# A hybrid convolution and attention kernel on one core: seeds in column groups, a stride-2 layer by image pairs, and two steps begun by halves

## The chip, the core and the metric

The kernel runs on one core of a Trainium2 chip. A core has a matrix engine (TensorE, PE in the profile, with its weight loads as PEld), three engines for element work (VectorE or DVE, ScalarE or ACT, GpSimd or POOL), a SyncE (SP) that issues DMAs, and 16 DMA engines between the chip's memory and its own. Each engine works through its own instructions in order and waits for others on semaphores. The metric is the time of one execution in microseconds (us); less is better.

## The reference

The input is four images of 32 channels with 16x16 pixels. They pass through an attention over pixels, a small U-net of 3x3 convolutions, an attention over channels of 32 with a mixture of 16 experts, and a last attention with a router over 8 experts. What the change touches:

```python
x = _L0_conv_ref(x, ...)                    # attention over the 256 pixels, plus x
x = x + _L1_conv_ref(_gn(x), ...)           # _gn: each channel of each image normalised

def basic_block(x, w1, w2, stride=1, ds=None):
    out = relu(conv3(x, w1, stride) * BN_S)
    out = conv3(out, w2, 1) * BN_S
    identity = conv1x1(x, ds, stride) * BN_S if ds is not None else x
    return relu(out + identity)
# blocks e0b0, e0b1 at 16x16; e1b0 (stride 2), e1b1 at 8x8; e2b0 (stride 2), e2b1 at 4x4
# then two deconvolutions back to 16x16, each with a skip from an earlier map

t = t + _L2_attn_ref(_ln_t(t)); t = t + _L2_ffn_ref(_ln_t(t), ...)
t = t + _L3_attn_ref(_ln_t(t)); t = t + _L3_ffn_ref(_ln_t(t), ...)
# both attentions: softmax(n n^T) n over 256 tokens of each image, then a residual
```

## The kernel before

Everything is held in the core's own memory and computed in float32; the four images of 32 channels fill 128 partitions. The program is written engine by engine, each list in its final order, and waits only on named semaphores.

**Normalisation and layout.** x1 is the result of the first attention, 128 partitions (image, channel) by 256 pixels. As soon as it is there SP issues 16 small DMAs (L308) that copy it into x1_cols, a layout in which the partitions are (column group, channel) and the four images stand side by side; cols_in counts their landing. Meanwhile VectorE normalises x1 into x1n (L391), 16 matmuls with the identity turn x1n into the same column layout in PSUM (gn_mm), and VectorE (partitions 0 to 63) and ScalarE (64 to 127) copy that into the map "gn", once in place and once moved by two columns (L397, L606).

**Convolutions.** A layer is one list of matmuls for each unit: a unit is a pair of images at 16x16, and all four images at 8x8 and 4x4. For each of three rows of the filter there are four matmuls, one for each group of 32 output partitions (a column group of the array), all reading 128 partitions. The second layer of a block adds its residual first: the seed, one matmul of 128x128 with a scaled identity (ident_bn) at stride 1, or four matmuls with the weights "ds" behind a stride-2 layer. A unit's output goes through VectorE (L405 in place, L407 moved) and ScalarE (L614, L616); conv_dve, moved_dve, conv_act and moved_act count these, and the next layer's unit waits for them. The first 8x8 layer, e1b0c1, has stride 2: it is one unit of four images and starts when both pairs of e0b1c2 are there. Every matmul is recorded at L690, the line of the helper `mm`.

**What stands on VectorE between two layers.** Behind its part of e1b0c1, VectorE makes base, the last skip of the U-net, in four operations (L418) that read x1_cols and so wait for all 16 copies (L415); its part of the next layer, e1b0c2, stands behind them.

**Attention over channels.** Two times: scores of each image, exponentials on ScalarE (image 0 in two halves, images 1 and 2 whole, image 3 in two parts), row sums den on VectorE (L470), values on TensorE, two transposes, a residual. `keep_warm(n)` puts n matmuls on constants into TensorE's list; nobody reads their result.

Of the kernel before, what the change touches and what calls it, by code (L numbers as in the profile page):

```python
# [6 lines left out]
ALU = mybir.AluOpType  # L7
ACT = mybir.ActivationFunctionType
AX = mybir.AxisListType
# [3 lines left out]
B, C, H, W = 4, 32, 16, 16  # L13
P = B * C
N = H * W
HALF = N // 128
# [18 lines left out]
J = 4  # L35
# [34 lines left out]
EG = E1 // QUADS  # L70

WARM_UPS, SOFTMAX_WARM_UPS, IMAGE_WARM_UPS, X1_WARM_UPS, X1N_WARM_UPS, CONV_WARM_UPS = 7, 2, 1, 3, 6, 1
LN_WARM_UPS = 3, 6, 7, 6
TOP_WARM_UPS, HOP_WARM_UPS, OUT_WARM_UPS, ATT_WARM_UPS, GATE_WARM_UPS, GATE_T_WARM_UPS = 5, 1, 1, 2, 5, 1
SMALL_WARM_UPS = 1
CONSTS = 3

# [1 line left out]
def build(nc, first, attn_vo, conv_w, gate_w, gate_b, w1, b1, w2, b2, router_w, router_b, expert_w, out):  # L79
    with ExitStack() as ctx:  # L80
# [147 lines left out]
        def inner(name, size, part=slice(0, P)):  # L228
            return maps[name][part, 0, :, 1:size + 1, 0:size // J]
# [10 lines left out]
        def conv_done(name, u=None):  # L240
            return max(n for n, (c, v) in enumerate(UNITS, 1) if c == name and u in (None, v))
# [17 lines left out]
        def rows(b):  # L259
            return slice(C * b, C * b + C)  # L260
# [76 lines left out]
        def _(dve):  # L337
# [50 lines left out]
            dve.bn_aggr(meanvar[:], stats[:]).then_inc(gn_stats, 1)  # L388
            dve.wait_ge(gn_stats, 1)
            dve.wait_ge(gn_rstd, 1)  # L390
            dve.tensor_scalar(x1n[:], x1[:], meanvar[:, 0:1], rstd[:, 0:1], ALU.subtract, ALU.mult).then_inc(x1n_ready, 1)  # L391

            dve.wait_ge(pads_ready, len(maps))
            for u, sl in enumerate(PAIRS):
# [69 lines left out]
                return [a[:, B * h:B * h + B] for h in range(HALF)]  # L464

            def attention(i, src, dst, ready):
                for b in range(B):
                    dve.wait_ge(att_probs, PARTS * i + (b + 2 if b < B - 1 else PARTS))
                    steps[0] += 1
                    dve.tensor_reduce(den[:, :, b], probs[:, b], AX.X, ALU.add).then_inc(dve_step, 1)  # L470
                dve.wait_ge(dve_step, steps[0])
                link(dve.reciprocal(rden_t[:], den[:]))
                steps[0] += HALF
                for h in range(HALF):
                    dve.wait_ge(att_turned, HALF * i + h + 1)
                    dve.tensor_tensor(mix[:, h], half(att_turned_bank[i][h][:, 0:128]), spread(rden_t[:, h]), ALU.mult).then_inc(dve_step, 1)
                for h in range(HALF):
                    dve.wait_ge(dve_step, steps[0] - HALF + h + 1)
                    dve.tensor_tensor(dst[:, B * h:B * h + B], mix[:, h], src[:, B * h:B * h + B], ALU.add).then_inc(ready, 1)
# [208 lines left out]
        def _(pe):  # L688
            def mm(o, w, r, start=True, stop=True):
                return pe.matmul(o, w, r, start=start, stop=stop, skip_group_check=True)  # L690
# [59 lines left out]

            keep_warm(X1_WARM_UPS)

            def by_column(to, a, b):
                for j in range(J):
                    last = mm(to[rows(j)], ident[:, rows(b)], a[:, S * j:S * j + S])
                return last

            keep_warm(X1N_WARM_UPS)
            pe.wait_ge(x1n_ready, 1)
            for b in range(B):  # L760
                last = by_column(gn_bank[b // 2][:, S * (b % 2):S * (b % 2) + S], x1n, b)
                if b % 2:
                    last.then_inc(gn_mm, 1)
            keep_warm(CONV_WARM_UPS)
            pe.wait_ge(bn_ready, 1)

# [10 lines left out]
            def conv(i, u):  # L777
# [9 lines left out]

                if name.endswith("c2"):
                    s_src, s_size, s_stride = CONVS[i - 2][0] if i > 1 else "gn", *CONVS[i - 1][1:]
                    if s_stride == 1:  # L790
                        mm(ps[:, 0:n], ident_bn[:], inner(s_src, s_size)[:, sl], stop=False)
                    else:
                        taps(bd[:, SLOT[name[:4] + "ds"][0], :],
                             lambda j: maps[s_src][:, 0, sl, 1:1 + s_size:2, j // 2:j // 2 + s_size // J - 1:2], start=True)

                def tap_rows(groups, dys=range(3)):
                    for dy in dys:
                        for j in groups:
                            last = mm(ps[rows(j), 0:n], bd[:, first + dy, rows(j)], window(src, size, sl, dy, stride, j),
                                      start=(dy == 0 and not name.endswith("c2")), stop=(dy == 2))  # L800
                    return last

                if i == 0:
                    pe.wait_ge(gn_dve, u + 1)
                    pe.wait_ge(gn_act, u + 1)
                    last = tap_rows(range(J))
                else:
                    v = u if size == o else len(units_of(size)) - 1
                    pe.wait_ge(conv_dve, conv_done(src, v))
# [53 lines left out]
                                 nrm[i][:, B * h:B * h + B, :].rearrange("p b c -> p (b c)"), ident[:]).then_inc(nt_mm, 1)  # L863

            def attention(i, n):
                def values(qh, b):
                    for h in range(HALF):
                        last = mm(bank[2 + qh][rows(b), 0:128], nrm[n][:, B * h + b, :],
                                  probs[:, b, h, 128 * qh:128 * qh + 128], start=(h == 0), stop=(h == HALF - 1))
                    return last  # L870
# [7 lines left out]
                            last.then_inc(att_mm, 1)  # L878
                keep_warm(ATT_WARM_UPS, bank[1])
                pe.wait_ge(t0_ready, 1)  # L880
                for b in range(B - 1):
                    pe.wait_ge(att_probs, PARTS * i + b + 2)
                    for qh in range(HALF):
                        values(qh, b)
# [169 lines left out]
```

## Time and profile before

| what | us |
|---|---|
| median of three runs | 77.18 (77.15 to 78.08) |
| the profiled execution's own time | 76.92 |
| its span, first to last instruction | 75.1 |

The span is 1.8 us shorter than the execution's own time, which is 0.26 us below the median. TensorE's granted clock stands at the upper of its two levels (2.4 GHz; 1.2 is the other) in every slice of the span. In the views below a row starts with its start and its length in us, or with its source line and engine; "x24" is the number of records (a float32 matmul leaves two), and brackets tell how long the engine stood idle before and what ended that. Matmul ends are modelled, so the starts carry the argument.

### The profile page before, as it was taken

The numbers are of one execution on the slowest core, as the hardware profiler recorded it, in microseconds if no ns is written. First come the engines' busy times: TensorE is split into PE (matmuls) and PEld (weight loads), VectorE is DVE, ScalarE is ACT, GpSimd is POOL, SyncE is SP. The second block draws the span as 40 slices with busy tenths as digits, with TensorE's granted clock in tenths as the row PEclk, the third lists the DMA queues.
The fourth block names the chain that finished last, engine by engine and source line by source line (L and its number), as shares of the span: only waits on it lengthen the run. The fifth ranks groups of instructions, "written<-read, shape, count | busy, mean of one in ns | idle before, by whom it ended". The sixth has DMA issues, their size and how long they took to land.

```text
span 75.1 us, 2351 instructions
## 1 busy us (share of the span) xinstructions
PE 64.2 (85%) x952; PEld 43.0 (57%) x964; DVE 40.3 (54%) x170; ACT 29.6 (39%) x104; POOL 6.7 (9%) x24
## 2 busy tenths in 40 slices
PE   5999999968999788887859987979886998989970
PEld 2266755436687558565635853737552595465960
DVE  3014994735554462412643986562166198679950
ACT  3420997135443332100338525184714662425000
POOL 5991000000000000000000000000000000002400
PEclk9999999999999999999999999999999999999999
DMA  0999999400000000000000000000000000000011
GB/s 3 287 357 386 383 378 365 135 9 13 13 18 18 13 9 4 9 0 0 9 0 0 0 0 0 0 0 9 0 0 0 0 9 0 0 0 0 4 29 41
DMA packets 4382, 4.69 MB, mean 62 GB/s; under 512 B 1555, under 2 KB 3348, under 8 KB 4372
## 3 DMA queue, kind: packets, MB, share of 16 engines
q1 hardware_dynamic: 4082, 4.36, 17.2%
q10 hardware_dynamic: 290, 0.20, 0.9%
q8 instruction: 7, 0.11, 0.7%
q14 instruction: 3, 0.02, 0.1%
HBM read 4.29 MB, written 0.13 MB: 59 GB/s over the span
## 4 chain that ended last, share of the span: by engine, by line
PE 66%; DVE 14%; issue 6%; ACT 6%; DMA 4%; DVEq 0%; ACTq 0%
PE psum L690 59%; DMA first_s<-first_dram 4%; PE psum L706 3%; PE psum L862 2%; DVE rest L539 1%; ACT ln_log L622 1%; DVE best L526 1%; PE psum L891 1%; DVE ln_stats L445 1%; DVE nrm L453 1%; DVE n_t L458 1%; ACT prob L660 1%; ACT att_cols L649 1%; DVE t L517 1%; DVE att L382 1%
## 5 line engine op out<-in xcount | busy, mean ns | idle before, releaser
L690 PE MATMUL psum<-const-bfloat16-1.0 128*128 128x512 bf16 (+1 forms) x66 | 19.7, 401 | 1.3 <-PEq L1047 0.8
L690 PEld LDWEIGHTS psum<-const-bfloat16-1.0 128*128 128x128 bf16 x78 | 7.4, 105 | 8.3 <-issue 4.6
L470 DVE TENSOR_REDUCE den<-probs 128x2 f32<-128x512 f32 x8 | 4.9, 680 | 3.5 <-ACT probs L637 3.5
L622 ACT ACTIVATE ln_log<-ln_stats,eps 128x4 f32<-128x4 f32 x8 | 2.2, 299 | 10.9 <-DVE ln_stats L445 10.9
L326 POOL MEMSET best<- 128x48 f32 x1 | 0.1, 138 | 61.3 <-DVE best L526 61.3
L690 PEld LDWEIGHTS psum<-probs,nrm 128*32 128x32 f32 x64 | 4.4, 109 | 0.9 <-issue 0.9
L690 PE MATMUL psum<-probs,nrm 128*32 128x128 f32 x64 | 4.9, 275 | 0.0
L585 ACT ACTIVATE probs<-psum,negmax 128x256 f32<-128x256 f32 x8 | 3.7, 482 | 0.0
L690 PE MATMUL psum<-map_e0b1c,bd 128*32 128x128 f32 (+1 forms) x80 | 3.0, 269 | 0.7 <-DVE map_e0b1c L405 0.5
L690 PE MATMUL psum<-ident,weighed 128*128 128x128 f32 x24 | 3.1, 285 | 0.2 <-DVE weighed L551 0.2
L690 PE MATMUL psum<-map_e0b0c,bd 128*32 128x128 f32 x96 | 3.2, 274 | 0.0
L690 PEld LDWEIGHTS psum<-ident,weighed 128*128 128x128 f32 x24 | 2.9, 191 | 0.5 <-DVE weighed L551 0.4
L361 DVE TENSOR_REDUCE negmax<-psum 128x2 f32<-128x512 f32 x4 | 2.6, 683 | 1.0 <-PE psum L690 1.0
L690 PE MATMUL psum<-n_t 32*128 32x256 f32 x32 | 2.3, 398 | 0.9 <-DVE n_t L458 0.9
L706 PE MATMUL psum<-ident,probs 128*128 128x128 f32 x16 | 3.0, 286 | 0.1
L690 PEld LDWEIGHTS psum<-map_e0b0c,bd 128*32 128x32 f32 x96 | 2.5, 108 | 0.5 <-DVE map_e0b0c L405 0.2
L690 PEld LDWEIGHTS psum<-map_e0b1c,bd 128*32 128x32 f32 x80 | 2.0, 109 | 1.2 <-issue 1.0
L706 PEld LDWEIGHTS psum<-ident,probs 128*128 128x128 f32 x16 | 1.8, 140 | 1.3 <-ACT probs L585 0.9
L405 DVE TENSOR_SCALAR map_e0b0c<-psum 64x128 f32<-64x128 f32 x4 | 1.1, 282 | 2.4 <-PE psum L690 2.4
L356 DVE TENSOR_SCALAR q<-psum,first_s 128x128 f32<-128x128 f32 x2 | 0.6, 347 | 3.3 <-PE psum L690 3.3
L637 ACT ACTIVATE probs<-psum 128x256 f32<-128x256 f32 x4 | 1.5, 383 | 2.0 <-PE psum L690 1.9
L453 DVE TENSOR_TENSOR nrm<-ln_c,ln_rstd 128x128 f32<-128x128 f32 x8 | 2.0, 288 | 0.6
(185 smaller groups left out, 120.3 us busy)
## 6 DMA issues: line engine op xcount, KB each, us to landing
bd<-conv_w_dram SPq DMA_DIRECT2D x10, 192.0 KB, 4.0
bd<-conv_w_dram SPq DMA_DIRECT2D x4, 256.0 KB, 4.6
first_s<-first_dram SPq DMA_DIRECT2D x1, 258.0 KB, 3.3
w1s<-w_dram SPq DMA_DIRECT2D x1, 256.0 KB
w2s<-w_dram SPq DMA_DIRECT2D x1, 256.0 KB
expert_ws<-expert_w_dram SPq DMA_DIRECT2D x1, 256.0 KB
x_cols<-x SPq DMA_DIRECT2D x16, 8.0 KB, 1.8
attn_vos<-attn_vo_dram ACTq DMA_DIRECT2D x1, 128.0 KB, 3.5
```

The lines of the kernel that those rows point to most:

```text
L361: dve.tensor_reduce(negmax[:, b], scores(b)[:].rearrange("p (h n) -> p h n", h=HALF), AX.X, ALU.max, negate=True).then_inc(max_ready, 1)
L382: dve.tensor_tensor(att[:, i], pv_bank[h][:, 0:128], rden[:, i], ALU.mult).then_inc(dve_step, 1)
L405: dve.tensor_scalar(inner(name, o, LOWER)[:, sl], columns(ps[LOWER, 0:n], sl, o), BN, 0.0, ALU.mult, ALU.max).then_inc(conv_dve, 1)
L445: dve.bn_stats(ln_stats[:, h, 2 * j:2 * j + 2].rearrange("p u s -> p (u s)"), src[h][:, 2 * j:2 * j + 2].rearrange("p u c -> p c u")).then ...
L453: dve.tensor_tensor(nrm[i][:, B * h:B * h + B, :], ln_c[:, h], spread(ln_rstd[:, h]), ALU.mult).then_inc(n_ready, 1)
L470: dve.tensor_reduce(den[:, :, b], probs[:, b], AX.X, ALU.add).then_inc(dve_step, 1)
L585: act.activation(probs[:, b, h, :], image_scores(b, h), ACT.Exp, bias=negmax[:, b, h:h + 1], accum_out=prob_sums[:, b, h:h + 1]).then_inc( ...
L622: act.activation(ln_log[:, h], ln_stats[:, h, :, 2], ACT.Ln, scale=1.0 / C, bias=eps[:, 0:1]).then_inc(act_step, 1)
L637: act.activation(probs[:, 0, h], token_scores(0, h), ACT.Exp, scale=scale).then_inc(att_probs, 1)
L690: return pe.matmul(o, w, r, start=start, stop=stop, skip_group_check=True)
L706: last = pe.transpose(to[:, width * j:width * j + 128], probs[:, b, h, 128 * j:128 * j + 128], ident[:])
L862: pe.transpose(turned_n[i][h][:, 128 * h:128 * h + 128], nrm[i][:, B * h:B * h + B, :].rearrange("p b c -> p (b c)"), ident[:]).then_inc(n ...
```

## The change

Five edits. The residual seeds of the 16x16 layers (e0b0c2 and e0b1c2, two units each) become four matmuls of 32 output partitions in place of one of 128. The layer e1b0c1 runs its twelve matmuls for images 0 and 1 and then again for 2 and 3, each with its own waits. x1n is made in two halves of 128 pixels, and its 16 transposing matmuls come in two groups of eight, the first behind the first half. In both attentions the values and the row sums of image 0 are begun when the first half of its exponentials is there. And two counts of keep_warm fall by one: ahead of the values of both attentions, and ahead of the last transposes.

```diff
-LN_WARM_UPS = 3, 6, 7, 6
-TOP_WARM_UPS, HOP_WARM_UPS, OUT_WARM_UPS, ATT_WARM_UPS, GATE_WARM_UPS, GATE_T_WARM_UPS = 5, 1, 1, 2, 5, 1
+LN_WARM_UPS = 3, 6, 7, 5
+TOP_WARM_UPS, HOP_WARM_UPS, OUT_WARM_UPS, ATT_WARM_UPS, GATE_WARM_UPS, GATE_T_WARM_UPS = 5, 1, 1, 1, 5, 1
...
-            dve.tensor_scalar(x1n[:], x1[:], meanvar[:, 0:1], rstd[:, 0:1], ALU.subtract, ALU.mult).then_inc(x1n_ready, 1)
+            for i in (slice(0, 128), slice(128, N)):
+                dve.tensor_scalar(x1n[:, i], x1[:, i], meanvar[:, 0:1], rstd[:, 0:1], ALU.subtract, ALU.mult
+                                  ).then_inc(x1n_ready, 1)
...
-                for b in range(B):
+                for h in range(HALF):
+                    dve.wait_ge(att_probs, PARTS * i + h + 1)
+                    steps[0] += 1
+                    dve.tensor_reduce(den[:, h, 0:1], probs[:, 0, h], AX.X, ALU.add).then_inc(dve_step, 1)
+                for b in range(1, B):
...
-            pe.wait_ge(x1n_ready, 1)
-            for b in range(B):
-                last = by_column(gn_bank[b // 2][:, S * (b % 2):S * (b % 2) + S], x1n, b)
-                if b % 2:
-                    last.then_inc(gn_mm, 1)
+            for h in range(HALF):
+                pe.wait_ge(x1n_ready, h + 1)
+                for b in range(B):
+                    for j in (2 * h, 2 * h + 1):
+                        last = mm(gn_bank[b // 2][rows(j), S * (b % 2):S * (b % 2) + S], ident[:, rows(b)],
+                                  x1n[:, S * j:S * j + S])
+                    if h == 1 and b % 2:
+                        last.then_inc(gn_mm, 1)
...
-                    if s_stride == 1:
+                    if s_size == H and s_stride == 1:
+                        taps(ident_bn, lambda j: inner(s_src, s_size)[:, sl], start=True)
+                    elif s_stride == 1:
                         mm(ps[:, 0:n], ident_bn[:], inner(s_src, s_size)[:, sl], stop=False)
...
+                elif size == H and stride == 2:
+                    for v, pair in enumerate(PAIRS):
+                        pe.wait_ge(conv_dve, conv_done(src, v))
+                        pe.wait_ge(moved_dve, wide_done(src, v))
+                        pe.wait_ge(moved_act, wide_done(src, v))
+                        last = tap_rows(range(J), of=pair, cols=slice(n // 2 * v, n // 2 * v + n // 2))
...
-                for b in range(B - 1):
+                for h in range(HALF):
+                    pe.wait_ge(att_probs, PARTS * i + h + 1)
+                    for qh in range(HALF):
+                        values(qh, 0, (h,))
+                for b in range(1, B - 1):
```

TensorE's list from the second unit of e0b1c2 (its seed reads map_e0b0c) to the first matmuls of e1b0c2 (the four "ds" matmuls, which wait for conv_in5) reads so before; map_e0b1c as the source of 32x64 matmuls is the layer e1b0c1, and the matmul on a constant is a keep_warm:

```order
L690 MATMUL psum<-map_e0b0c,ident_bn 128x128
L690 MATMUL psum<-map_e0b1c,bd 32x128 [waits moved_act,moved_dve,conv_dve]
L690 MATMUL psum<-map_e0b1c,bd 32x128 x11
L690 MATMUL psum<-map_e0b1c,bd 32x64 [waits conv_act,conv_dve,conv_in4]
L690 MATMUL psum<-map_e0b1c,bd 32x64
L690 MATMUL psum<-map_e0b1c,bd 32x64 [waits moved_act,moved_dve]
L690 MATMUL psum<-map_e0b1c,bd 32x64 x9
L690 MATMUL psum<-const-bfloat16-1.0 128x512
L690 MATMUL psum<-map_e0b1c,bd 32x64 [waits conv_in5]
```

The same stretch of TensorE's list in the changed kernel (mm is at L696 there):

```order
L696 MATMUL psum<-map_e0b0c,ident_bn 32x128 x4
L696 MATMUL psum<-map_e0b1c,bd 32x128 [waits moved_act,moved_dve,conv_dve]
L696 MATMUL psum<-map_e0b1c,bd 32x128 x11
L696 MATMUL psum<-map_e0b1c,bd 32x32 [waits moved_dve,moved_act,conv_dve,conv_in4]
L696 MATMUL psum<-map_e0b1c,bd 32x32 x11
L696 MATMUL psum<-map_e0b1c,bd 32x32 [waits moved_act,moved_dve,conv_dve]
L696 MATMUL psum<-map_e0b1c,bd 32x32 x11
L696 MATMUL psum<-const-bfloat16-1.0 128x512
L696 MATMUL psum<-map_e0b1c,bd 32x64 [waits conv_in5]
```

The seed has become four matmuls, and e1b0c1 24 in place of 12, of which the first twelve no longer stand behind the second pair's wait.

VectorE's list in the changed kernel, from its part of e1b0c1 (L407, L409) over the four operations that make base (L420) to its part of e1b0c2:

```order
L407 TENSOR_SCALAR map_e1b0c<-psum 64x4x8x2 [waits conv_mm]
L409 TENSOR_SCALAR map_e1b0c<-psum 64x4x8x2
L420 SCALAR_TENSOR_TENSOR base<-map_e0b1c,x_cols 128x64 [waits cols_in,conv_dve,conv_act]
L420 SCALAR_TENSOR_TENSOR base<-map_e0b1c,x_cols 128x64 x3
L407 TENSOR_SCALAR map_e1b0c<-psum 64x4x8x2 [waits conv_mm]
```

Nothing has moved here: in the kernel before the same five rows stand in the same order, two lines higher (L405, L407, L418).

## Rows read from the trace of the kernel before

**Rows 1.** The profile's page: granted clock in 40 slices, and the chain by engine.

```profile
PEclk9999999999999999999999999999999999999999
PE 66%; DVE 14%; issue 6%; ACT 6%; DMA 4%; DVEq 0%; ACTq 0%
```

**Rows 2.** The chain that ended last, in order of time: start us, us, what.

```profile
0.73 3.28 DMA first_s<-first_dram
...
15.74 0.43 DVE x1n L391
...
16.21 0.47 PE psum L690 x16
...
17.52 7.93 PE psum L690 x198
...
27.03 1.17 PE psum L690 x33
```

**Rows 3.** Timeline of VectorE, 18 to 29 us.

```profile
18.44 0.28 DVE L405 TENSOR_SCALAR map_e0b0c<-psum 64x128 f32<-64x128 f32 x1 [0.78 <-PE psum L690]
...
19.10 0.28 DVE L405 TENSOR_SCALAR map_e0b0c<-psum 64x128 f32<-64x128 f32 x1 [0.17 <-PE psum L690]
...
20.32 0.28 DVE L405 TENSOR_SCALAR map_e0b0c<-psum 64x128 f32<-64x128 f32 x1 [0.74 <-PE psum L690]
...
26.84 0.22 DVE L405 TENSOR_SCALAR map_e1b0c<-psum 64x64 f32<-64x64 f32 x1 [0.88 <-PE psum L690]
26.98 0.21 DVE L407 TENSOR_SCALAR map_e1b0c<-psum 64x64 f32<-64x64 f32 x1
27.11 0.61 DVE L418 SCALAR_TENSOR_TENSOR base<-map_e0b1c,x_cols 128x64 f32<-128x64 f32 x4
27.92 0.22 DVE L405 TENSOR_SCALAR map_e1b0c<-psum 64x64 f32<-64x64 f32 x1 [0.20 <-PE psum L690]
```

**Rows 4.** Timeline of TensorE, 17 to 32 us.

```profile
17.52 1.52 PE L690 MATMUL psum<-map_gn,bd 128*32 128x128 f32 x48 [0.33 <-DVE map_gn L397]
...
25.89 0.88 PE L690 MATMUL psum<-map_e0b1c,bd 128*32 128x64 f32 x24 [0.48 <-DVE map_e0b1c L405]
```

**Rows 5.** The 16 copies of x1, then the last alone: issue ns min/median/max, first and last start.

```profile
L308 SPq DMA_DIRECT2D x_cols<-x x16: 571/591/1529, 14.4 to 24.8; - x16
...
DMA to landing us min/median/max: 1.7/1.8/3.1
...
L308 SPq DMA_DIRECT2D x_cols<-x x1: 591/591/591, 24.8 to 24.8; - x1
...
DMA to landing us min/median/max: 1.8/1.8/1.8
```

**Rows 6.** Two of these copies, 20.6:22.4, and the instruction queue there and in 26.8:28.

```profile
L308 SPq DMA_DIRECT2D x_cols<-x x2: 592/1060/1529, 20.7 to 22.3; - x2
...
q8 instruction: 1, 0.02, 4.1%
...
q8 instruction: 1, 0.02, 7.6%
```

**Rows 7.** Timelines of TensorE and ScalarE in the first attention, 39 to 44 us.

```profile
40.15 0.61 PE L690 MATMUL psum<-const-bfloat16-1.0 128*128 128x512 bf16 x2
...
40.48 1.08 ACT L640 ACTIVATE probs<-psum 128x512 f32<-128x512 f32 x2
41.43 0.68 ACT L644 ACTIVATE probs<-psum 128x256 f32<-128x256 f32 x2
```

**Rows 8.** Ahead of the last transposes, TensorE and VectorE, 64 to 66 us.

```profile
64.64 1.00 PE L690 MATMUL psum<-const-bfloat16-1.0 128*128 128x320 bf16 x6
65.48 0.38 PE L862 MATMUL psum<-ident,nrm 128*128 128x128 f32 x2
...
64.78 0.49 DVE L453 TENSOR_TENSOR nrm<-ln_c,ln_rstd 128x128 f32<-128x128 f32 x2
```

**Rows 9.** Busy time, 28.3 to 36.5 us: PE, PEld, DVE, ACT, POOL, clock, DMA.

```profile
28.30:36.50 8.20, 6.73 (x246) 5.44 (x252) 2.21 (x12) 0.67 (x4) 0.00 (x0) 1.00 0.02 5
```

More of the change, by code:

```diff
@@ L751, in _ @@
             keep_warm(X1_WARM_UPS)
[L753 to L756, printed above, removed]
             keep_warm(X1N_WARM_UPS)
-            pe.wait_ge(x1n_ready, 1)
-            for b in range(B):
-                last = by_column(gn_bank[b // 2][:, S * (b % 2):S * (b % 2) + S], x1n, b)
-                if b % 2:
-                    last.then_inc(gn_mm, 1)
+            for h in range(HALF):
[6 more added lines that the diff above has]
+                        last.then_inc(gn_mm, 1)
             keep_warm(CONV_WARM_UPS)
@@ L794, in conv, with tap_rows @@
                              lambda j: maps[s_src][:, 0, sl, 1:1 + s_size:2, j // 2:j // 2 + s_size // J - 1:2], start=True)
-                def tap_rows(groups, dys=range(3)):
+                def tap_rows(groups, dys=range(3), of=sl, cols=slice(0, n)):
                     for dy in dys:
                         for j in groups:
-                            last = mm(ps[rows(j), 0:n], bd[:, first + dy, rows(j)], window(src, size, sl, dy, stride, j),
+                            last = mm(ps[rows(j), cols], bd[:, first + dy, rows(j)], window(src, size, of, dy, stride, j),
                                       start=(dy == 0 and not name.endswith("c2")), stop=(dy == 2))
@@ L865, in attention, with values @@
             def attention(i, n):
-                def values(qh, b):
-                    for h in range(HALF):
+                def values(qh, b, halves=range(HALF)):
+                    for h in halves:
                         last = mm(bank[2 + qh][rows(b), 0:128], nrm[n][:, B * h + b, :],
```

## The prediction

> **What bounds the kernel now.** I began with the page's last lines [rows 1]: the granted clock is at its upper level in all 40 slices, and 66% of the chain that ended last is TensorE, 14% VectorE. So an instruction saved on TensorE is worth time only where TensorE really sets the pace, and that is read stage by stage. Second the chain in order of time [rows 2]: from 17.52 to 25.45 us it is one piece of TensorE work, the layers at 16x16, and nothing of another engine stands between. Third the timeline of VectorE [rows 3], as matmul ends are modelled and the start of an evacuation is not: a unit of twelve matmuls without a seed comes 0.66 us after the one ahead of it (18.44 to 19.10), a unit with a seed 1.22 us (19.10 to 20.32). Fourth TensorE around e1b0c1 [rows 4]: it waits 0.48 us for the second pair's evacuation and starts at 25.89. Last, because base on VectorE waits for them and the diff does not touch them, the 16 copies of x1 [rows 5]: SP issues them one behind the other from 14.4 to 24.8 us, and the last lands 1.8 us after its issue, at 26.6. Base runs at 27.11 [rows 3], half a microsecond later. That slack is what this change uses up.
>
> **Seeds.** A seed costs 1.22 − 0.66 = 0.56 us now [rows 3]. In four column groups it looks like one more row of four taps on as many columns, and three such rows take 0.66, so 0.22. That is 0.34 less for each seed, 1.36 for four; the ends are 0 (four matmuls as dear as the one) and 1.36. VectorE has 0.28 us for each of its two operations in a unit [rows 3] and keeps up with a unit in 0.88.
>
> **e1b0c1 by pairs.** Its first twelve matmuls run while the second pair is being evacuated, in the 0.48 us that TensorE waits there [rows 4]. What stays behind the second pair is twelve matmuls of 32 columns in place of twelve of 64. All 24 halved columns would save half of 0.88, 0.44; but 24 records of 64 columns take 0.88 where 48 of 128 take 1.52, 0.76 for 24 [rows 4]: narrower matmuls are hardly shorter, so the other end is 0. I take 0.2, between them.
>
> **x1n in halves.** The whole takes 0.43 us [rows 2]. Two operations on half the elements: evacuations of 64 elements follow each other by 0.14 (26.84 to 26.98) and last 0.22, together 0.36, where one of 128 lasts 0.28 [rows 3]. So the second half is there 0.08 later. Half of the identity matmuls (0.47 us for 16 records, [rows 2]) have run by then, but they fall on two column groups at a time, so what is left for the first pair of images is as deep as before. I take +0.10. It would be nothing if the halves overlapped fully, and +0.29 if every matmul went strictly in the list's order: 0.08 and about half of that 0.47.
>
> So VectorE would be ready for its part of e1b0c2 at 27.92 − 1.36 − 0.2 + 0.1 = **26.46**, 1.46 us earlier.
>
> **But base stands in front of it.** The four operations of base wait for all 16 copies, and e1b0c2's evacuation is queued behind them on VectorE; TensorE's next layer, e1b1c1, waits for that evacuation. Nothing makes the copies earlier: they start with x1, which the change leaves alone, and each issue takes 0.59 us of SP [rows 5]. Base lasts 0.61 [rows 3], and I add 0.04 for seeing the semaphore, an estimate (the ends are 0 and 0.1). With the last landing at 26.6 the evacuation comes at 26.6 + 0.65 = 27.25, not 26.46. VectorE comes to base at 27.11 − 1.46 = 25.65 and stands for about a microsecond.
>
> **And the copies may land later.** One issue of the 16 took 1529 ns against 591, and it is the one at 20.7 in whose window a packet of the instruction queue lies [rows 6]: 0.94 us lost for the copies behind it. The next such packet lies behind 26.8 [rows 6], about the start of e1b0c2 at 27.03 [rows 4], after the last issue. The changed list has 12 more matmuls by the seeds, 24 records and their weight loads. That is as much as e1b0c1 has in the kernel before (24 records, [rows 4]), so the same count of instructions is reached about one layer earlier, where e1b0c1 begins: 25.89 − 0.48 − 1.36 = 24.05 at the earliest, and 25.1 if TensorE is already in the second twelve. The last two issues of copies stand between 24.2 and 25.4 [rows 5]. So the packet can fall into one of them and hold it by up to 0.94: a landing between 26.6 and 27.5. I take the middle, 27.1. Then e1b0c2's evacuation starts at 27.1 + 0.65 = **27.75**, and of the 1.46 us of this stage 0.17 is left.
>
> **The later edits.** In the attentions ScalarE's exponentials run without a gap from 40.48 to 42.11 [rows 7], and the values end behind the last of them; an earlier start for image 0 and one warm-up less (0.31 us) shorten what doesn't wait. 0.02 for each attention, ends 0 and 0.2. Row sums have slack for the same reason: the last one, too, stands behind the last exponential. Ahead of the last transposes six warm-ups run from 64.64, and the transposes start at 65.48, 0.14 us for each warm-up; the second half of nrm is there at 64.78 + 0.49 = 65.27 [rows 8]. Five end at 65.34, still behind it: 0.14 gained, ends 0 and 0.2.
>
> **The sum.** 0.17 + 0.04 + 0.14 = 0.35 us. Against the profiled execution's own 76.92 that is 76.57; it lies 0.26 below the median, so the median comes to 77.18 − 0.35 = **76.8 us**.
>
> **Rivals.** (A) The third packet costs the copies nothing. They land at 26.6 as before, the evacuation starts at 27.25, the stage gains 0.67: 0.67 + 0.18 = 0.85, 76.3 us. For it: two packets lie in the two windows of [rows 6], and I see a hold in only one, as no copy is issued in the other. Against it: the one copy that could be held was, and by more than its own length. The Trainium skill, "Runtime: NRT & Kernel Launch", section "Instruction fetch mechanics", says that instructions are refilled in blocks of 256, and that crossing a block costs one bump of a DMA queue's tail, "mostly hidden". By that rule alone this rival would be the forecast. The trace differs for a neighbour of that queue: 1529 ns beside 591 [rows 6].
>
> (B) The copies do not bind, because without any hold 16 issues at 0.59 to 0.63 end their last start at 23.9, which lands at 25.7 and frees the evacuation at 26.35, ahead of 26.46. The whole gain of 1.46 + 0.18 stands: 75.5 us. Against it: the packet near 20.7 is still there (its place hangs on instructions ahead of most of the change), and the copies need it to be harmless.
>
> (C) Slower: TensorE has nothing to do while VectorE waits for the copies. It would be ready for e1b1c1 1.46 us earlier than now and starts 0.17 earlier, so it stands without work for 1.3 us, where its wait ahead of e1b0c1 was 0.48 [rows 4]. If the granted clock falls to its lower level there, what follows doubles until it is back: the matmuls from 28.3 to 36.5 are busy 6.73 us [rows 9], and a third of them doubled is 2.2. That gives 76.8 + 2.2 = 79.0; it is over 2% slower from 1.9 us of such work. Against it: the clock was at its upper level in every slice of the span [rows 1], the first 3.28 us of which pass on a DMA [rows 2].
>
> That the change does not do what it says is a small case: if column groups don't share the array in a seed, 1.36 is gone; the copies still land at 26.6 to 27.5, and nothing but 0.1 to 0.3 is left: 77.0, inside the range.
>
> **How the numbers follow.** The forecast 0.47; (A) 0.28; (B) 0.07; (C) 0.10; 0.08 for copies held longer (to 27.9) or an x1n dearer than 0.1, 77.2 to 77.7. The range 76.1 to 77.6 holds the forecast, (A) with 0.2 more from the attentions or the packet, and most of the last: 0.82. A difference of 2% (75.64 and 78.72) is about what a measurement of this kernel can tell from no change. Faster by more is only (B) and a little, 0.08; slower by more is (C), 0.09; within, 0.83.
>
> **What would show it.** Units with a seed 0.88 apart on VectorE in place of 1.22; VectorE idle by 1 to 1.5 us ahead of base, with a copy of x1 as what ended it; an issue of 1.5 us among the last copies, near a third instruction packet at 24 to 25; TensorE idle ahead of e1b1c1; five warm-ups and transposes 0.14 earlier. The prediction is wrong if base starts as soon as VectorE comes to it, if its wait is shorter than half a microsecond, or if the clock leaves its upper level behind 26 us.

## The result, and the profile after

The changed kernel took **79.06 us** (median of four executions, 78.51 to 80.64) beside 77.33 us of the kernel before: 1.022 times as long, with an interval of 1.015 to 1.028. Measured again it was 79.47 beside 77.48, a ratio of 1.020 (1.011 to 1.029). These ratios leave out the executions that lie more than 1.5% above the fastest of their kernel. The forecast was 76.8, and its range ended at 77.6.

The profiled execution's own time is 78.59, its span 76.8. The page, for [rows 1]: the granted clock is at its upper level in every slice, and TensorE has grown in the chain from 66% to 69%, "issue" from 6% to 8%. q8 brings instructions: eight packets and 0.13 MB, so 16 KB each.

```profile
PEclk9999999999999999999999999999999999999999
...
q8 instruction: 8, 0.13, 0.8%
...
PE 69%; DVE 14%; issue 8%; ACT 6%; DVEq 0%; ACTq 0%
```

Part of the difference has nothing to do with the change. Ahead of x1 the two programs are the same, yet the addition that makes x1 starts at 14.97 and not at 13.97. The timeline of TensorE at the start of both (the kernel before first):

```profile
4.06 1.31 PE L690 MATMUL psum<-first_s 128*128 128x256 f32 x6
...
5.21 0.60 PE L690 MATMUL psum<-const-bfloat16-1.0 128*128 128x512 bf16 x2
```

```profile
3.88 2.08 PE L696 MATMUL psum<-first_s 128*128 128x256 f32 x6
...
5.74 1.06 PE L696 MATMUL psum<-const-bfloat16-1.0 128*128 128x512 bf16 x2
```

The same matmuls take 2.08 us in place of 1.31, and two on a constant 1.06 in place of 0.60. That is the pace that run 8 below shows at a granted clock of 0.51, where one such matmul takes 0.61 us and not 0.39. So this execution seems to have started slow for longer; the granted clock is no proof of it, as it reads the upper level here in both profiles. The changed kernel's own five profiled executions start that addition anywhere from 14.04 to 15.05, and those of the kernel before and of the runs built on it from 13.46 to 14.98. I take the 1.0 us as chance, and from here on stretches are compared from x1.

VectorE, for [rows 3]:

```profile
20.28 0.28 DVE L407 TENSOR_SCALAR map_e0b0c<-psum 64x128 f32<-64x128 f32 x1 [0.17 <-PE psum L696]
...
21.15 0.29 DVE L407 TENSOR_SCALAR map_e0b0c<-psum 64x128 f32<-64x128 f32 x1 [0.39 <-PE psum L696]
...
24.41 0.28 DVE L407 TENSOR_SCALAR map_e0b1c<-psum 64x128 f32<-64x128 f32 x1 [0.39 <-PE psum L696]
...
26.23 0.28 DVE L407 TENSOR_SCALAR map_e0b1c<-psum 64x128 f32<-64x128 f32 x1 [1.34 <-PE psum L696]
...
27.33 0.22 DVE L407 TENSOR_SCALAR map_e1b0c<-psum 64x64 f32<-64x64 f32 x1 [0.63 <-PE psum L696]
...
27.87 0.63 DVE L420 SCALAR_TENSOR_TENSOR base<-map_e0b1c,x_cols 128x64 f32<-128x64 f32 x4 [0.19 <-DMA x_cols<-x]
28.42 0.22 DVE L407 TENSOR_SCALAR map_e1b0c<-psum 64x64 f32<-64x64 f32 x1
```

A unit with a seed now comes after 0.87 us (20.28 to 21.15): the seeds gain what was worked out. But the second unit of e0b1c2 comes 1.82 us after the first (24.41 to 26.23), and base hardly waits. TensorE, for [rows 4], shows why:

```profile
24.36 0.42 PE L696 MATMUL psum<-map_e0b1c,bd 128*32 128x128 f32 x8
25.51 0.93 PE L696 MATMUL psum<-map_e0b1c,bd 128*32 128x128 f32 x40 [0.72 <-issue]
...
29.61 0.22 PE L696 MATMUL psum<-map_e1b0c,ident_bn 128*128 128x64 f32 x1 [0.16 <-issue]
30.18 0.22 PE L696 MATMUL psum<-map_e1b0c,ident_bn 128*128 128x64 f32 x1 [0.35 <-issue]
...
34.65 0.27 PE L696 MATMUL psum<-map_e2b1c,bd 128*32 128x16 f32 x9 [0.57 <-issue]
```

It stands in the middle of a unit, in the middle of a single seed (29.61 to 30.18: two records of one matmul), and in the middle of a layer at 4x4, where no semaphore is waited for. Between the ends of the stands the windows count (engine: busy us and records in brackets):

```profile
25.50:30.15 4.65, 3.44 (x122) 2.92 (x125) 2.07 (x12) 1.44 (x8) 0.00 (x0) 1.00 0.05 11
30.15:34.60 4.45, 3.30 (x124) 2.46 (x125) 0.97 (x6) 0.34 (x2) 0.00 (x0) 1.00 0.01 4
```

122 matmuls and 125 weight loads, then 124 and 125. Run 7 below, where TensorE waits for no semaphore, shows a block to be 256 instructions; here TensorE's own wait instructions, which the windows don't count, and a few missing records fill the rest. The reading that the runs test: **TensorE has used up a block before the next one is there.** Of [rows 5] and [rows 6] the counterpart is that the copies are held here too (one issue of 1687 ns), but it costs little, because TensorE is late itself:

```profile
L308 SPq DMA_DIRECT2D x_cols<-x x16: 573/591/1687, 15.4 to 26.0; - x16
...
DMA to landing us min/median/max: 1.7/1.8/3.1
```

The later edits came out as forecast. For [rows 7], ScalarE's exponentials still run without a gap (42.04 + 1.08, then 42.99 + 0.68). For [rows 8], five warm-ups, and the transposes stand 0.07 us behind nrm in place of 0.21:

```profile
42.04 1.08 ACT L646 ACTIVATE probs<-psum 128x512 f32<-128x512 f32 x2
42.99 0.68 ACT L650 ACTIVATE probs<-psum 128x256 f32<-128x256 f32 x2
...
66.85 0.38 PE L874 MATMUL psum<-ident,nrm 128*128 128x128 f32 x2
...
66.29 0.49 DVE L455 TENSOR_TENSOR nrm<-ln_c,ln_rstd 128x128 f32<-128x128 f32 x2
```

### The profile page after: what moved, and what is told of

Same layout as the page of the kernel before. It is cut to its first block, busy times and chain, and to the rows that moved or that the text cites. A ratio compares the mean times of both kernels' runs of the same rounds, so it can differ in the third digit from the quotient of the medians.

```text
span 76.8 us, 2445 instructions
## 1 busy us (share of the span) xinstructions
PE 64.2 (84%) x997; PEld 43.9 (57%) x1009; DVE 41.0 (53%) x173; ACT 29.7 (39%) x104; POOL 6.7 (9%) x24
## 4 chain that ended last, share of the span: by engine, by line
PE 69%; DVE 14%; issue 8%; ACT 6%; DVEq 0%; ACTq 0%
PE psum L696 62%; PE psum L712 3%; PE psum L874 2%; DVE rest L545 1%; ACT ln_log L628 1%; DVE best L532 1%; PE psum L907 1%; DVE ln_stats L447 1%; DVE nrm L455 1%; DVE n_t L460 1%; ACT prob L666 1%; ACT att_cols L655 1%; DVE t L523 1%; DVE att L382 1%; DVE map_gn L399 1%
## 5 line engine op out<-in xcount | busy, mean ns | idle before, releaser
L696 PE MATMUL psum<-const-bfloat16-1.0 128*128 128x512 bf16 (+1 forms) x63 | 19.6, 411 | 1.3 <-PEq L1063 0.8
L696 PEld LDWEIGHTS psum<-const-bfloat16-1.0 128*128 128x128 bf16 x75 | 7.4, 107 | 8.2 <-issue 4.4
L696 PE MATMUL psum<-probs,nrm 128*32 128x128 f32 x64 | 5.4, 276 | 0.0
L696 PEld LDWEIGHTS psum<-probs,nrm 128*32 128x32 f32 x64 | 4.8, 109 | 0.5 <-issue 0.5
L696 PE MATMUL psum<-map_e0b1c,bd 128*32 128x128 f32 (+2 forms) x104 | 3.1, 246 | 1.3 <-issue 1.0
L476 DVE TENSOR_REDUCE den<-probs 128x2 f32<-128x512 f32 x6 | 3.7, 680 | 0.1
L696 PE MATMUL psum<-ident,weighed 128*128 128x128 f32 x24 | 3.1, 285 | 0.5 <-DVE weighed L557 0.5
L696 PEld LDWEIGHTS psum<-ident,weighed 128*128 128x128 f32 x24 | 2.9, 191 | 0.8 <-DVE weighed L557 0.7
L696 PEld LDWEIGHTS psum<-map_e0b1c,bd 128*32 128x32 f32 x104 | 2.3, 111 | 1.7 <-issue 1.2
L696 PE MATMUL psum<-map_e0b0c,bd 128*32 128x128 f32 x96 | 3.2, 272 | 0.0
L696 PE MATMUL psum<-n_t 32*128 32x256 f32 x32 | 2.3, 398 | 0.9 <-DVE n_t L460 0.9
L472 DVE TENSOR_REDUCE den<-probs 128x1 f32<-128x256 f32 x4 | 1.6, 420 | 2.6 <-ACT probs L643 2.6
L696 PEld LDWEIGHTS psum<-map_e0b0c,bd 128*32 128x32 f32 x96 | 2.6, 108 | 0.3 <-issue 0.2
L407 DVE TENSOR_SCALAR map_e0b1c<-psum 64x128 f32<-64x128 f32 x4 | 1.1, 283 | 2.3 <-PE psum L696 2.3
```

What stands on the lines that cost most here:

```text
L407: dve.tensor_scalar(inner(name, o, LOWER)[:, sl], columns(ps[LOWER, 0:n], sl, o), BN, 0.0, ALU.mult, ALU.max).then_inc(conv_dve, 1)
L472: dve.tensor_reduce(den[:, h, 0:1], probs[:, 0, h], AX.X, ALU.add).then_inc(dve_step, 1)
```

## The experiments

Theory F is that TensorE stands for its instructions. Theory C is that of the prediction: base waits for the copies. Theory D is that each edit costs or gains where it stands and nothing else happens.

**1. The seeds alone.**

```diff
-                    if s_stride == 1:
+                    if s_size == H and s_stride == 1:
+                        taps(ident_bn, lambda j: inner(s_src, s_size)[:, sl], start=True)
+                    elif s_stride == 1:
```

> The kernel before with one edit of the five: the four 16x16 seeds in column groups (48 instructions more on TensorE). Theory F (instruction fetch: TensorE runs through a block of 256 instructions faster than the next block arrives, and stands at the end of the block): the gain of 1.36 us by seeds is there in the distances of VectorE's evacuations (0.88 in place of 1.22), but TensorE stands about 1 us in the second unit of e0b1c2, at the same instruction as in the changed kernel (0.99 there), since the instructions ahead of it are as many; behind that 48 instructions fewer than in the changed kernel, so the later stands shrink below 0.3 each. In all 0.1 to 0.5 us faster than before. Theory C (my prediction: base waits for the copies): base is held by the landing of the copies, a wait of 0.5 to 1.5 us of VectorE, e1b0c2's evacuation at 27.25 to 27.75, no stand of TensorE within a layer; also 0.1 to 0.7 faster. Theory D (each edit costs or gains only where it stands): the whole 1.36 faster. F and C are told apart by where TensorE stands.

Measured: 79.38 us (77.70 to 80.68) beside 77.39, ratio 1.030 (1.020 to 1.041). VectorE and TensorE of its profiled execution (77.70):

```profile
27.81 0.63 DVE L418 SCALAR_TENSOR_TENSOR base<-map_e0b1c,x_cols 128x64 f32<-128x64 f32 x4 [2.17 <-DMA x_cols<-x]
```

```profile
28.66 0.67 PE L690 MATMUL psum<-map_e1b0c,bd 128*32 128x64 f32 x24 [2.01 <-DVE map_e1b0c L405]
```

No stand in e0b1c2: F's place was wrong in this execution. It is theory C, bigger than I had priced it. Counted from x1's addition (13.81 here, 13.97 before), VectorE had gained 1.39 us by the last unit and then waited 2.17, and e1b0c2's evacuation, at 28.36, starts 0.60 later than before. The seeds alone gain nothing: this execution, the only one of the four at the upper clock throughout, took about as long as the kernel before. The ratio of 1.030 comes from the other three, with a mean granted clock of 0.957 to 0.978, which took 79.10 to 80.68.

**2. The changed kernel with e1b0c1 whole** (48 instructions fewer behind the 16x16 units).

```diff
-                elif size == H and stride == 2:
-                    for v, pair in enumerate(PAIRS):
...
```

> The changed kernel with e1b0c1 again as twelve matmuls for four images (48 instructions fewer), all else as changed. Theory F: the stand in the second unit of e0b1c2 stays (about 1 us, nothing ahead of it has changed), the stands at the two later blocks (0.57 and 0.75 in the changed kernel) go or fall below 0.3, and 0.26 of the pairs' own gain is lost: 0.7 to 1.1 us faster than the changed kernel, so about 78.1. Theory D: the pairs' own 0.26 is lost and nothing comes back: 0.2 to 0.3 slower than the changed kernel. Theory C: base has more slack to wait for the copies, the time stays within 0.2.

Measured: 77.17 (76.56 to 80.37) beside 77.39, ratio 0.997 (0.991 to 1.002), about 2 us less than the changed kernel's medians, more than F expected; part of that is the clock, as the executions at the upper clock lie 1.3 us apart in the mean (76.56 to 77.28 here, 77.40 to 78.59 for the changed kernel). In the profile the stand in the second unit of e0b1c2 has shrunk to 0.48 (TensorE):

```profile
24.23 0.65 PE L696 MATMUL psum<-map_e0b1c,bd 128*32 128x128 f32 x16 [0.48 <-issue]
```

The two later ones are gone, and base did not wait. D is out.

**3. The changed kernel without the copies.** Base reads x1 in its own layout, so that part of the result is left out.

```diff
-                    sp.dma_start(x1_cols[rows(j), S * b:S * b + S], x1[rows(b), S * j:S * j + S]).then_inc(cols_in, 16)
...
-                    dve.wait_ge(cols_in, 16 * B * J)
...
-                                                 scalar=BN, in1=columns(x1_cols[:, S * b:S * b + S], one, H),
+                                                 scalar=BN, in1=columns(x1[:, S * b:S * b + S], one, H),
```

> The changed kernel without the 16 copies of x1: the layout x1_cols isn't made, and base reads x1 in its own layout (that part of the result is left out). It tells whether the copies on SP are what makes the instruction packets late (1.95 us behind the crossing of the block in the changed kernel, 0.05 ahead of it in the one before). If the copies delay the packets (theory C in its second form): the packets come within about 1 us of the crossing, the stands of 0.99, 0.57 and 0.75 us go, and the time falls by 2 us or more, to about 76.8. Theory F, the fetch is slow by itself: the stands stay within 0.2 us of what they were, only base's wait (0.2 us) goes: 0 to 0.3 us faster than the changed kernel.

Measured: 78.95 (78.43 to 79.19) beside 77.39, ratio 1.024 (1.017 to 1.031). The three stands are where they were:

```profile
24.71 0.92 PE L692 MATMUL psum<-map_e0b1c,bd 128*32 128x128 f32 x40 [0.75 <-issue]
...
29.38 0.22 PE L692 MATMUL psum<-map_e1b0c,ident_bn 128*128 128x64 f32 x1 [0.35 <-issue]
...
34.13 0.27 PE L692 MATMUL psum<-map_e2b1c,bd 128*32 128x16 f32 x9 [0.86 <-issue]
```

So the copies are not what makes the instructions late. The reverse, that instruction packets hold the copies, is not touched by this run.

**4. The kernel before with more instructions and no more work.** Ten warm-ups (eight behind layers, two behind the deconvolutions) in eight pieces each; a group of eight takes 0.41 us where the one took 0.39.

```diff
-                    keep_warm(SMALL_WARM_UPS)
+                    for h in range(HALF):
+                        for j in range(J):
+                            mm(bank[7][rows(j), N * h:N * h + N], warm[:, rows(j)], warm[:, 0:N])
```

> The kernel before, but each of the warm-ups behind the layers at 8x8, 4x4 and the two deconvolutions (one matmul of 128x512 each) is cut into eight of 32 output partitions by 256 columns, in four column groups: the same array time by columns, 14 instructions more for each. No seed, pair or x1n is touched. Theory F: the blocks that end at about 30.8 and 34.7 us are used up in less than the fetch takes, TensorE stands at one or two block ends with nothing that it waits for by semaphore, and the kernel is 0.6 to 1.8 us slower than before. Theories C and D: within 0.2 us of before.

Measured: 78.72 (78.56 to 78.86) beside 77.39, ratio 1.022 (1.016 to 1.027). No edit of the change is in it, and it is about as slow as the changed kernel, in its two executions at the upper clock (78.56 and 78.86) as in the two others. TensorE stands in a layer at 4x4 for 1.12 us, where the kernel before (first row) does not:

```profile
32.87 0.38 PE L690 MATMUL psum<-map_e2b1c,bd 128*32 128x16 f32 x24
...
34.09 0.27 PE L690 MATMUL psum<-map_e2b1c,bd 128*32 128x16 f32 x10 [1.12 <-issue]
```

**5. The changed kernel with base moved** behind e1b1c1 and e1b1c2.

```diff
-                if name == "e1b0c1":
+                if name in ("e1b1c1", "e1b1c2"):
...
-                    for b in range(B):
+                    for b in (0, 1) if name == "e1b1c1" else (2, 3):
```

> The changed kernel with base moved on VectorE: two of its four operations behind e1b1c1's evacuation, two behind e1b1c2's, so e1b0c2's evacuation no longer stands behind the wait for the copies. Theory C (my prediction: that wait takes 1.3 us of the change's gain): about 1.3 us faster than the changed kernel. Theory F (TensorE stands for instructions, at the second unit of e0b1c2 and again at the next two blocks, and so comes to e1b0c2 late enough that base hardly waits, 0.19 us): 0 to 0.3 us faster, the stands at the same places.

Measured: 77.93 (77.00 to 78.52) beside 77.48, ratio 1.005 (0.997 to 1.013): 1.1 to 1.5 us less than the changed kernel, as C said and F did not. In its profile the stand in e0b1c2 is small (units 1.12 apart in place of 0.87), and the two later ones remain (0.90 and 0.59 shown as idle):

```profile
29.49 0.22 PE L696 MATMUL psum<-map_e1b0c,ident_bn 128*128 128x64 f32 x1 [0.90 <-issue]
...
33.97 0.27 PE L696 MATMUL psum<-map_e2b1c,bd 128*32 128x16 f32 x9 [0.59 <-issue]
```

**6. The seeds alone, and base moved.** Its edit is those of 1 and 5 together.

> The kernel before with the seeds in column groups alone, and base moved on VectorE as in the run above. With the seeds alone and base in its place VectorE waited 2.17 us for the copies and TensorE 2.01. Theory C: that wait goes, and the seeds' 1.36 us are gained in full: 75.8. Theory F: the wait goes, but TensorE now comes to the block that ends at about 32 us earlier than its instructions do, and stands there 0.3 to 1.0 us: 0.4 to 1.1 faster than before, 76.2 to 76.9.

Measured: 76.85 (75.77 to 77.88) beside 77.48, ratio 0.978 (0.970 to 0.985). In its profile (75.77) TensorE stands nowhere in these layers, and base, in its new place, waits 0.39 us for the copies without holding up a layer: VectorE's part of the last 8x8 layer comes 1.37 us earlier than before, counted from x1. Beside run 1 this is theory C shown: the same seeds, with the wait for the copies and without it. Two of the four executions took 77.75 and 77.88 at the upper clock; no trace shows why.

**7. The fetch by itself**: 640 small matmuls behind the last one of the kernel before.

```diff
+            for n in range(160):
+                for j in range(J):
+                    mm(bank[7][rows(j), 0:32], warm[:, rows(j)], warm[:, 0:32])
```

> The kernel before with 640 small matmuls on constants (32 columns, in four column groups in turn) behind TensorE's last, whose results nobody reads: 1280 instructions in a row without a wait, and no copies or weights moving beside them. It measures the disputed cost by itself. Theory F: TensorE stands between the blocks of 256, each takes 4.3 to 4.8 us from one stand's end to the next, so the stream is 20 to 23 us long. Rival: the instructions go out at the rate of the 16x16 layers (48 in 0.66 us, 13.7 ns each) without a gap, 17.6 us or less; then the stands have another reason than the fetch's own rate.

Measured: 89.35 (88.70 to 89.90). TensorE, and three blocks as windows:

```profile
75.25 1.19 PE L690 MATMUL psum<-const-bfloat16-1.0 128*32 128x32 bf16 x128 [1.35 <-issue]
78.70 1.21 PE L690 MATMUL psum<-const-bfloat16-1.0 128*32 128x32 bf16 x128 [2.26 <-issue]
82.15 1.23 PE L690 MATMUL psum<-const-bfloat16-1.0 128*32 128x32 bf16 x128 [2.24 <-issue]
```

```profile
75.20:78.65 3.45, 1.19 (x128) 1.10 (x128) 0.00 (x0) 0.00 (x0) 0.00 (x0) 1.00 0.02 5
78.65:82.10 3.45, 1.21 (x128) 1.11 (x128) 0.00 (x0) 0.00 (x0) 0.00 (x0) 0.65 0.02 5
82.10:85.55 3.45, 1.23 (x128) 1.13 (x128) 0.00 (x0) 0.00 (x0) 0.00 (x0) 0.50 0.02 5
```

128 matmuls and 128 loads run in 1.2 us, then TensorE stands 2.2 us, block after block. So the stands are F's, but the size I had put on a block, 4.3 to 4.8, is 3.45 here. The third window is at the lower clock and takes the same 3.45: the fetch sets the pace, not the array. The packets of the instruction queue, found in windows of 0.05 us, say the same: they move at 72.85, 76.35 and 79.80, and TensorE goes on 2.4 us behind each; in the result's profile they move at 22.85, 27.70 and 32.45, and the three stands end 2.2 to 2.7 us behind them (25.51, 30.18, 34.65). What makes a block 4.5 us in the layers lies ahead of the packet: from the end of a stand to the next packet it is 2.2 us there and 1.1 here. Why, stays open.

**8. The changed kernel again.**

> The changed kernel once more. Its profiled execution reached the upper clock level at 6.7 us, the one before at 4.4, and the work ahead of x1, which the change leaves alone, took 1.0 us longer. Theory F and a clock that rises anywhere in that stretch by chance: the executions spread over a microsecond or more, the fastest at 77.5 to 78.0, and the profiled one differs from before's by that rise plus the stands of TensorE less the seeds' 1.36. Rival, the change itself holds back the clock's rise: all executions are above 78.4 and the profile shows the rise behind 6 us again.

Measured: 79.47 (78.49 to 80.02), ratio 1.020 (1.011 to 1.029). All of its executions were above 78.4, as the rival said, but its profiled one (80.02) gave another reason than either: VectorE, TensorE, the copies, and a window of 29.5 to 33 us whose next to third last number is the granted clock.

```profile
25.90 0.22 DVE L407 TENSOR_SCALAR map_e1b0c<-psum 64x64 f32<-64x64 f32 x1 [0.63 <-PE psum L696]
...
28.42 0.63 DVE L420 SCALAR_TENSOR_TENSOR base<-map_e0b1c,x_cols 128x64 f32<-128x64 f32 x4 [2.18 <-DMA x_cols<-x]
28.97 0.21 DVE L407 TENSOR_SCALAR map_e1b0c<-psum 64x64 f32<-64x64 f32 x1
```

```profile
29.28 0.91 PE L696 MATMUL psum<-map_e1b0c,bd 128*32 128x64 f32 x24 [2.03 <-DVE map_e1b0c L407]
```

```profile
L308 SPq DMA_DIRECT2D x_cols<-x x16: 569/591/1461, 14.9 to 25.3; - x16
...
DMA to landing us min/median/max: 1.7/1.8/3.1
```

```profile
29.50:33.00 3.50, 3.50 (x76) 2.43 (x72) 0.72 (x5) 0.67 (x4) 0.00 (x0) 0.51 0.03 7
```

No stand in e0b1c2, as with the seeds alone; instead VectorE waits 2.18 us for the copies. One issue was held (1461 ns) and one of the last copies took 3.0 us to land in place of 1.8. TensorE stood 2.03 us, and then its clock was at the lower level: 24 records of 64 columns take 0.91 us in place of 0.68.

**9. Seeds, attentions and last transposes as changed, x1n and e1b0c1 as before, base moved.**

> The kernel before with three of the five edits (seeds in column groups, attention by halves with one warm-up less, one warm-up less ahead of the last transposes) and base behind e1b1c1's and e1b1c2's evacuations; x1n whole, e1b0c1 whole. If the changed kernel's time was lost to the wait for the copies (C) and to TensorE standing for instructions (F, worst with the pairs' 48 more), both are small here: the seeds' 1.36 us less at most 0.5 of stands, 0.14 of the last transposes, 0.04 of the attentions: 1.0 to 1.6 us faster than before, 75.8 to 76.4 (the seeds with base moved alone came to 0.9775 of before). If the loss was in the clock alone, it is as slow as the changed kernel in some executions.

Measured: **75.98** (75.46 to 77.44) beside 77.41, ratio 0.988 (0.983 to 0.994). It beats both kernels.

**10. The pairs alone.**

> The kernel before with e1b0c1 by pairs alone (48 instructions more on TensorE, behind the 16x16 units). Theory F: the pairs gain 0.26 us at e1b0c1, and TensorE stands 0.3 to 0.7 us at the block ends that follow, which it reaches 48 instructions earlier in the program: between 0.1 faster and 0.5 slower than before. Theory C: e1b0c2 has 0.2 us of slack ahead of base, so the gain is lost there, 0.0 to 0.1 faster. Theory D: 0.26 faster.

Measured: 78.19 (76.52 to 79.78) beside 77.41, ratio 0.997 (0.991 to 1.003). Undecided: the median is higher, the ratio is not. In the profile e1b0c1 gains its 0.26, and a stand of 0.62 us at a later block, in the first deconvolution, takes it back.

**11. The seeds alone, with the wait for the copies filled by warm-ups.** Theory K is that idle TensorE loses its clock there.

```diff
-                    keep_warm(SMALL_WARM_UPS)
+                    keep_warm(9 if name == "e1b0c2" else SMALL_WARM_UPS)
```

> The seeds alone, base in its old place (so VectorE waits for the copies), and nine matmuls on constants in place of one behind e1b0c2, which fill about 1.7 of the 2.0 us that TensorE stood there. Theory K (the executions of 79 to 80.7 us of the seeds alone are those in which the granted clock falls after that idle time): no execution above about 78.5, the median 77.0 to 77.9, and no lower clock in the records of 25 to 35 us. Rival, the clock falls whatever TensorE does there: the spread stays, 77.7 to 80.7.

Measured: 78.92 (77.39 to 80.12), ratio 1.012 (1.004 to 1.019). The mean granted clock was below the upper level in two executions of six, where it had been in three of four with the wait left idle. The spread stayed, so K is not shown by this run. VectorE still waited 2.01 us for the copies in its profile.

**12. The control: the kernel before with base moved.**

> The control: the kernel before with base alone moved, behind e1b1c1 and e1b1c2. In the kernel before base was not late (0.2 us of slack ahead of e1b0c2's evacuation), so the move by itself gains nothing: within 0.2 us of before. If it gained 0.3 us or more, the gain of the runs with base moved would be the move's and not the seeds'.

Measured: 76.85 (76.55 to 78.02) beside 77.41, ratio 1.000 (0.995 to 1.004). The medians lie 0.56 apart, but the ratio shows no gain from the move by itself.

**13 to 15. The changed kernel, three more executions.**

> The changed kernel again, one look. One execution showed TensorE standing 0.99 us in the second unit of e0b1c2 and base hardly waiting; another showed no such stand and base waiting 2.2 us for the copies. If these are two walls one behind the other (F and C together), every execution shows one of them at least, and from the addition that makes x1 to e1b0c2's evacuation it takes 13.4 to 14.5 us in each, where the kernel before took 13.95. If the first execution was the exception, this one shows base's wait of about 2.2 us and no stand.

> The changed kernel, one more look, as the one before it. Theories F and C together: a stand of over 0.5 us ahead of e1b0c1, or a wait of base of over 1.5 us, one of the two.

> The changed kernel, a last look, with the same expectation: a stand of TensorE of over 0.5 us ahead of e1b0c1, or a wait of base of over 1.5 us.

Measured: 79.19, 77.40 and 79.45, with one execution of the kernel before at 77.53. The first two stand in e0b1c2 (TensorE of the second below), the third waits for the copies (VectorE):

```profile
24.61 0.93 PE L696 MATMUL psum<-map_e0b1c,bd 128*32 128x128 f32 x40 [0.75 <-issue]
...
33.48 0.27 PE L696 MATMUL psum<-map_e2b1c,bd 128*32 128x16 f32 x9 [0.59 <-issue]
```

```profile
29.03 0.63 DVE L420 SCALAR_TENSOR_TENSOR base<-map_e0b1c,x_cols 128x64 f32<-128x64 f32 x4 [2.16 <-DMA x_cols<-x]
```

All five profiled executions of the changed kernel meet one of the two, three the stand and two the wait; none meets both or neither. The instruction packets tell them apart. Counted from x1's addition, the packet for the block that begins in e0b1c2 moves at 6.6 and 6.9 us where TensorE did not stand (runs 15 and 8) and at 7.9, 7.9 and 8.2 where it did (the result, runs 13 and 14). The packet after it moves at 11.9 and 11.7 us in runs 15 and 8, while the last copy is under way, and at 12.5 to 12.8 in the three others: by these times TensorE's stand also puts off the packet that would have held the copy. And of its eleven executions seven had a mean granted clock of 0.956 to 0.978, of 50 of the kernel before measured with these runs four. Those with an undisturbed clock are 77.40 to 78.59.

## Why the prediction was wrong

The execution of 77.40 us came to full pace about as early as the one before (x1's addition at 14.04 and 13.97) and kept the upper clock, so the two spans, 75.6 and 75.1, compare stage by stage. By VectorE's starts, run 14 less the kernel before: start +0.07; x1n +0.19; seeds −1.38; the stand in e0b1c2 +0.98; pairs −0.25; the two later stands +0.15 and +0.77; behind them −0.10; attentions −0.04; last transposes −0.13; and 0.25 in the router's last operations. The sum is +0.5.

- **Seeds**: forecast 1.36, measured 1.38. Right. **Pairs**: 0.2 forecast, 0.25 measured. **Attentions** 0.04 and **last transposes** 0.14: right. **x1n**: 0.10 forecast, 0.19 measured, inside its ends.
- **Base in front of e1b0c2**: the mechanism was right where an execution meets it, and runs 1, 8 and 15 show it where it was put, but its size was wrong. In the three others base waited 0.2 us or less, which the prediction had named as a sign of being wrong. I let the instruction packet hold one issue and took the landing at 27.1, at most 27.5. In run 8 base starts at 28.42; x1 is 0.49 later there, so that is 27.9 in the clock of [rows 3], 0.8 later than the 27.11 of the kernel before. Two packets counted: one held an issue as before, the next held a copy under way, 3.0 us in place of 1.8. I had put that second packet at 24.05 to 25.1; it moved at 25.7 (26.20 in run 8), behind the last issue, where it could hold only a landing. I had priced the hold of an issue and not that of a landing, though [rows 5] had 3.1 as its longest. With that, the gain ahead of base becomes a loss: e1b0c2's evacuation starts 0.56 later than before, counted from x1, where 0.17 earlier was forecast.
- **The term that was missing**: TensorE's own instructions. The prediction worked out when TensorE reaches the count at which the third packet had come, asked what that packet does to the copies, and did not ask whether TensorE comes to the end of its block before the packet. The prediction put this at nothing without a reason; in run 14 the stands cost 0.98 + 0.15 + 0.77 = 1.90 us, more than the seeds gain. The change puts 96 instructions into the convolutions (24 matmuls, each two records and two loads); run 4 shows that instructions alone cost this, run 3 that the copies do not cause it, and run 7 that it happens with hardly anything but the packets on the core's DMA queues (DMA share 0.02). The Trainium skill, "Runtime: NRT & Kernel Launch", section "Instruction fetch mechanics", calls the crossing of a block "mostly hidden". Here it is hidden as long as a block lasts long enough: 0.98 and 0.77 us were not.
- **Rival C**, the clock falling behind the wait, had 0.10 and 1.3 us of idle time. It came with 2.03 us of idle time (run 8: granted clock 0.51 from 29.5 to 33), and the changed kernel's clock was lower in seven executions of eleven. That the wait causes it is not shown. For it: in runs 8 and 15 the clock falls right behind the wait. Against it: in run 1 it stays up behind 2.01 us of the same wait; run 3, which has no copies to wait for, was lower in three executions of four; and the falls at 56 us, in run 13 and a second one in run 8, stand behind neither wall. Its price was too high as well: from e1b1c1's matmuls to the second deconvolution run 8 takes 7.26 us (29.28 to 36.54) and the kernel before 6.31 (28.29 to 34.60), 0.95 more and not 2.2. That the median of 79.06 lies at this rival's 79.0 does not confirm it: the execution of 78.59 kept the upper clock.
- The two walls stand one behind the other. Whichever an execution meets, it loses more than the seeds gain, and each hides the other: base moved alone leaves two of the stands (77.93), the pairs undone alone ends near the time before (77.17), and only with base moved and fewer instructions do the seeds show (runs 6 and 9, 76.85 and 75.98).

Open: why the packet behind e0b1c2 is early in some executions and late in others; the 0.25 us in the router; and what lowers the clock late in the kernel.

## What to carry to other kernels

Before a matmul is split into smaller ones, count instructions as well as columns: where TensorE is through a block of 256 in less than it takes to fetch the next (3.45 us alone, about 4.5 in these layers), a shorter instruction list can be worth more than a shorter matmul. Before a stage is made faster, list what is queued behind its engines' waits on DMAs whose start it doesn't move, and move that out of the way in the same change. When one wall is taken away and nothing comes of it, look for the next one before the edit is given up.

## What was not expected of the hardware

A block of 256 TensorE instructions took 3.45 us to come with hardly anything else going on, and the same at either clock, while the engine ran through it in 1.2 us. A stand for instructions can fall between the two records of one float32 matmul (29.61 and 30.18). And executions of one program differ by a microsecond before its first attention ends: x1's addition starts at 14.04 in one of the changed kernel and at 15.05 in another.
